# Sixteen-head attention inside a four-layer kernel: queries and keys projected by feature and spread by DMA, other PSUM banks for scores and maxima

### What is the reference?

```python
x = x + attn_a(layernorm(x))         # router, top 128 of 512 tokens, mirrored rows
x = x + experts(layernorm(x))        # 8 experts of 128 -> 512 -> 128, one per token
h = layernorm(x)                     # x: 16 rows of 512 tokens of 128 features
q, k, v = split(h @ w_qkv.T)         # 16 heads of 8 features
q, k = rope(q), rope(k)              # y * cos + rotate_half(y) * sin
p = softmax(q @ k.T / sqrt(8))       # for each row and head: 512 x 512
x = x + (p @ v) @ w_out.T
x = x + experts(layernorm(x))
```

### Which lines change?

Queries and keys are projected with features on partitions, once plain and once with the halves of each head swapped (four 512-column float32 matmuls a row), so that the rotation is two whole multiplications and a sum. GpSimd splits the result into three bf16 parts; they are written to DRAM and read back by 24 DMAs a row into the six slots of `q_t` and `k_t`, which now have three buffers each. The turning matmuls and the copies of ACT and DVE behind them are gone. Values are projected apart, four 128-column matmuls, and ACT writes them to the value tile. `values` runs on all 512 columns at once instead of two halves. The maxima tiles have two banks instead of three, the scores three instead of two. The pipeline starts one row later, the maxima matmul takes 48 lines of a slot instead of 64, and small work of the other stages is placed at other steps.

```diff
...
+    kept = [[dram(f"kept{n}{k}", (P, 3, L), BF16) for k in range(2)] for n in range(2)]
...
-                rot1 = sb("rot1", [P, TPB, H, DH], to=own)
-                rot2 = sb("rot2", [P, TPB, H, DH], to=own)
-                qk = [sb(f"qk{k}", [P, TPB * H, DH], to=own) for k in range(2)]
-                rest = sb("rest", [P, TPB * H, DH], to=own)
-
-                stack = [[sb(f"stack{n}{k}", [P, TPB * H, SLOT], BF16, to=own) for k in range(2)] for n in range(2)]
+                wide = sb("wide", [P, 2, TPB, D], to=own)
+                turn_t = [sb(f"turn_t{k}", [P, L], to=own) for k in range(2)]
+                wp = sb("wp", [P, 2, 2, D], to=own)
+                raw_t = [[sb(f"raw_t{k}{n}", [P, L], to=own) for n in range(2)] for k in range(2)]
+                by_cos, by_sin, rest = ([sb(f"{m}{k}", [P, L], to=own) for k in range(2)] for m in ("by_cos", "by_sin", "rest"))
+                parts = [sb(f"parts{k}", [P, PARTS, L], BF16, to=own) for k in range(2)]
                 tables = table_memory(1, own)
-                q_t = [sb(f"q_t{k}", [P, PAIRS, L], BF16, to=own) for k in range(2)]
-                k_t = [sb(f"k_t{k}", [P, PAIRS, L], BF16, to=own) for k in range(2)]
+                q_t = [sb(f"q_t{k}", [P, PAIRS, L], BF16, to=own) for k in range(3)]
+                k_t = [sb(f"k_t{k}", [P, PAIRS, L], BF16, to=own) for k in range(3)]
...
-                p_s = [ps(f"p_s{k}", [P, L], to=own) for k in range(2)]
-                p_max = [ps(f"p_max{k}", [P, L], to=own) for k in range(3)]
+                p_s = [ps(f"p_s{k}", [P, L], to=own) for k in range(3)]
+                p_max = [ps(f"p_max{k}", [P, L], to=own) for k in range(2)]
...
-                    return p_max[n % 8 % 3]
+                    return p_max[n % 2]
...
+                def rotate_and_split(e, o, b, k):
+
+                    e.wait_ge(turn_ready, 2)
+                    e.wait_ge(proj_ready, PROJ * b + 2 * k + 2)
+                    o.mark(e.tensor_tensor(by_cos[k][:], raw_t[k][0][:], turn_t[0][:], ALU.mult))
+                    o.run(e.tensor_tensor(by_sin[k][:], raw_t[k][1][:], turn_t[1][:], ALU.mult))
+                    o.run(e.tensor_tensor(rest[k][:], by_cos[k][:], by_sin[k][:], ALU.add))
+                    need(e, parts_out[k], 16 * b)
+                    o.run(e.tensor_copy(parts[k][:, 0, :], rest[k][:]))
+                    o.run(e.tensor_tensor(rest[k][:], rest[k][:], parts[k][:, 0, :], ALU.subtract))
+                    o.run(e.tensor_copy(parts[k][:, 1, :], rest[k][:]))
+                    o.run(e.tensor_tensor(rest[k][:], rest[k][:], parts[k][:, 1, :], ALU.subtract))
+                    o.run(e.tensor_copy(parts[k][:, 2, :], rest[k][:]))
+                    e.sem_inc(parts_ready[k], 1)
...
+                        def spread(b, k):
+
+                            hold(sp, parts_ready[k], b + 1, passed)
+                            hold(sp, rows_set, 2 * min(b + 1, 3), passed)
+                            hold(sp, s_done, GH * STEPS * (b - 2), passed)
+                            to = (q_t, k_t)[k][b % 3]
+                            order = ((0, 0, 0, 1, 1, 2), (0, 1, 2, 0, 1, 0))[k]
+                            hold(sp, rows_in[k], 192 * (b - 1), passed)
+                            sp.dma_start(kept[b % 2][k], parts[k][:]).then_inc(parts_out[k], 16)
+                            hold(sp, parts_out[k], 16 * (b + 1), passed)
+                            kept_rows = kept[b % 2][k].rearrange("(a g d) s t -> a s d g t", a=2, d=DH)
+                            for a in range(2):
+                                for n in range(6):
+                                    at = a * SLOT + n * DH
+                                    sp.dma_start(to[at:at + DH, :, :], kept_rows[a, order[n]]).then_inc(rows_in[k], 16)
...
-                        def keys(b, par, g):
-
-                            dve.wait_ge(keyT_done, PAIRS * b + g + 1)
-                            need(dve, s_done, last_score(b - 2, g))
-                            dve.tensor_copy(k_t[par][:, g, :], p_ab[:, 0:L]).then_inc(key_ready, 1)
...
+                        def projected(b, i):
+
+                            act.wait_ge(proj_done, PROJ * b + i + 1)
+                            if i == 4:
+                                act.wait_ge(val_set, 6)
+                                need(act, o_done, STEPS * (b - 2))
+                                act.activation(by_head(val[b % 3])[:, :, :, 0:DH],
+                                               p_b[:].rearrange("p (j h d) -> p j h d", j=TPB, d=DH), ACT.Copy)\
+                                   .then_inc(proj_ready, 1)
+                                return
+                            k = i // 2
+                            if b == 1 and k == 1:
+                                act.wait_ge(rot_step0, 3)
+                            elif b:
+                                act.wait_ge(rot_step, 2 * ROT_STEPS * (b - 1) - (0 if k or b == 1 else ROT_STEPS) + 3)
+                            act.activation(raw_t[k][i % 2][:], p_b[:], ACT.Copy).then_inc(proj_ready, 1)
...
-                            act.activation(prob[s % 2][:, k, :], p_s[k % 2][:], ACT.Exp, scale=SCALE)\
-                               .then_inc(p_ready[k % 2], 1)
+                            act.activation(prob[s % 2][:, k, :], p_s[(GH * STEPS * b + GH * s + k) % 3][:], ACT.Exp, scale=SCALE)\
+                               .then_inc(p_ready, 1)
...
+                            n = GH * STEPS * b + GH * s + k
+                            need(pe, p_ready, n - 2)
                             rows = slot(h % 2)
-                            pe.matmul(p_s[k % 2][:], k_t[par][rows, h // 2, t * P:(t + 1) * P], q_t[par][rows, h // 2, :],
+                            pe.matmul(p_s[n % 3][:], k_t[b % 3][rows, h // 2, t * P:(t + 1) * P], q_t[b % 3][rows, h // 2, :],
                                       start=True, stop=True).then_inc(s_done, 1)
 
-                        def values(b, par, s, part):
+                        def values(b, par, s):
 
                             g, t = s // TPB, s % TPB
-                            if part == 0:
-                                for k in range(2):
-                                    pe.wait_ge(p_ready[k], 2 * STEPS * b + 2 * s + 2)
-                                if s == 0:
-                                    pe.wait_ge(val_ready, b + 1)
-                                if t == 0:
-                                    need(pe, o_ready, NG * b + g)
-                            cols = slice(part * L // 2, (part + 1) * L // 2)
+                            pe.wait_ge(p_ready, GH * STEPS * b + GH * s + GH)
+                            if s == 0:
+                                pe.wait_ge(proj_ready, PROJ * b + PROJ)
+                            if t == 0:
+                                need(pe, o_ready, NG * b + g)
                             for j in range(GH):
                                 at = (t * H + GH * g + j) * NV
-                                last = pe.matmul(p_o[VW * j:VW * (j + 1), cols], val[par][:, at:at + VW],
-                                                 prob[s % 2][:, j, cols],
-                                                 start=(t == 0 and part == 0), stop=(t == TPB - 1 and part == 1))
-                            if part:
-                                last.then_inc(o_done, 1)
-
-                        def turn_pair(b, par, g):
-
-                            if g == 0:
-                                pe.wait_ge(stack_ready, b + 1)
-                            for k, to in enumerate((p_bb, p_ab)):
-                                shared("ba"[k], ((query_ready, key_ready)[k], PAIRS * b + g + 1))
-                                for j in range(TPB):
-                                    last = pe.transpose(to[:, j * P:(j + 1) * P],
-                                                        stack[par][k][:, j * H + 2 * g:j * H + 2 * g + 2, :]
-                                                        .rearrange("p h s -> p (h s)"), identb[:])
-                                last.then_inc((queryT_done, keyT_done)[k], 1)
-
-                        def maxima(b, par, n):
+                                last = pe.matmul(p_o[VW * j:VW * (j + 1), :], val[b % 3][:, at:at + VW],
+                                                 prob[s % 2][:, j, :],
+                                                 start=(t == 0), stop=(t == TPB - 1))
+                            last.then_inc(o_done, 1)
...
+                            need(pe, max_read, H * TPB * b + n - 1)
+                            rows = slice(a * SLOT, a * SLOT + MROW)
+                            pe.matmul(max_bank(n)[:], q_t[b % 3][rows, g, j * P:(j + 1) * P], k_t[b % 3][rows, g, :],
...
+                        def project(b, i):
+
+                            shared("b", (proj_ready, PROJ * b + i + 1))
+                            if i == 4:
+                                for j in range(TPB):
```

(103 more changed lines are left out.)

155 lines of the change are left out of this document (57 added, 98 removed).

### What does the profiler show before the change?

One profiled execution on the slowest core, in us unless ns is written; L12 is line 12 of the kernel. 1 busy time (PEld: TensorE's weight loads), 2 busy tenths in 40 slices (PEclk: granted clock), 3 DMA queues, 4 the chain that ended last, 5 costly groups with the idle time before them and its releaser, 6 DMA issues. The chain is left out here.

```text
span 1524.8 us, 38838 instructions
## 1 busy us (share of the span) xinstructions
PE 1269.6 (83%) x11175; PEld 713.7 (47%) x11176; DVE 1190.7 (78%) x3507; ACT 952.3 (62%) x2115; POOL 707.4 (46%) x821
## 2 busy tenths in 40 slices
PE   5145289992699999999999999999999998819997
PEld 4135279981233334433333433433343343319997
DVE  6898256655899999989989989989989995136664
ACT  4257245550138877777777777787777787605554
POOL 3227635555532462653553563563563422144554
PEclk8655589995569999999999999999999999959999
DMA  8022423321000000000000000000000000023332
GB/s 235 0 88 93 124 85 102 103 83 37 1 2 16 16 17 2 30 31 2 30 31 2 30 31 2 30 31 5 26 24 13 13 23 23 1 70 102 102 103 68
DMA packets 59953, 69.65 MB, mean 46 GB/s; under 512 B 8939, under 2 KB 49188, under 8 KB 59812
## 3 DMA queue, kind: packets, MB, share of 16 engines
q1 hardware_dynamic: 47808, 40.50, 9.4%
q0 software_dynamic: 10752, 26.30, 5.2%
q10 hardware_dynamic: 1252, 1.08, 0.3%
HBM read 36.57 MB, written 30.49 MB: 44 GB/s over the span
## 5 line engine op out<-in xcount | busy, mean ns | idle before, releaser
L1124 DVE TENSOR_REDUCE neg<-p_max 128x1 f32<-128x512 f32 x1024 | 677.2, 679 | 71.3 <-PE p_max L1368 67.8
L1262 ACT ACTIVATE prob<-p_s 128x512 f32<-128x512 f32 x1024 | 591.0, 606 | 200.5 <-PE p_s L1326 189.7
L1368 PE MATMUL p_max<-k_t,q_t 64*128 64x512 bf16 x1024 | 372.6, 400 | 29.4 <-DVE neg L1124 26.1
L1326 PE MATMUL p_s<-q_t,k_t 64*128 64x512 bf16 x1024 | 374.0, 388 | 5.8 <-ACT prob L1262 5.4
L1342 PE MATMUL p_o<-prob,val 128*32 128x256 f32 x4096 | 328.5, 392 | 8.4 <-ACT o_t L1268 7.8
L781 ACT ACTIVATE hid<-p_hid,pack 128x128 f32<-128x128 f32 x576 | 164.6, 368 | 176.1 <-PE p_hid L741 176.1
L1368 PEld LDWEIGHTS p_max<-k_t,q_t 64*128 64x128 bf16 x1024 | 84.0, 94 | 309.2 <-DVE neg L1124 179.9
L1022 POOL TENSOR_SCALAR x_h<-image,n_scale,n_bias 128x128 f32<-128x128 f32 x64 | 28.0, 452 | 366.8 <-DVE n_bias L110 366.8
L750 PE MATMUL p_res<-w_sb,hid 128*128 x1152 | 154.7, 277 | 1.1 <-DVE res L708 1.1
L741 PE MATMUL p_hid<-xn_t,w_blk 128*128 128x128 f32 x1152 | 155.3, 279 | 0.0
L696 DVE COPY w_blk<-w_sb 128x512 f32 x144 | 61.6, 428 | 119.7 <-PE p_hid L741 84.0
(11 more groups left out here) (230 smaller groups left out, 1825.6 us busy)
## 6 DMA issues: line engine op xcount, KB each, us to landing
x_blk<-sorted SPq DMA_DIRECT2D x144, 128.5 KB, 2.0
xb<-x SPq DMA_DIRECT2D x16, 256.0 KB, 3.1
xr<-x SPq DMA_DIRECT2D x16, 256.0 KB, 2.8
q_t<-neg_t SPq DMA_DIRECT2D x192, 4.0 KB
sorted<-pads SPq DMA_DIRECT2D x2, 1028.0 KB, 7.0
w_sb<-in_L_ffn_W_dram SPq DMA_DIRECT2D x1, 2048.0 KB, 10.4
x<-res,x_ids POOLq DMA_INDIRECT x72, 2.3
out_dram<-res,x_ids POOLq DMA_INDIRECT x72, 2.3
```

Of the source, the lines that this page charges most:

```text
L1124: dve.tensor_reduce(neg[:, j, 2 * g + a:2 * g + a + 1], max_bank(n)[:], AX.X, ALU.max, negate=True)\
L1262: act.activation(prob[s % 2][:, k, :], p_s[k % 2][:], ACT.Exp, scale=SCALE)\
L1326: pe.matmul(p_s[k % 2][:], k_t[par][rows, h // 2, t * P:(t + 1) * P], q_t[par][rows, h // 2, :], start=True, stop=True).then_inc(s_done, 1)
L1368: pe.matmul(max_bank(n)[:], q_t[par][slot(a), g, j * P:(j + 1) * P], k_t[par][slot(a), g, :], start=True, stop=True).then_inc(max_done, 1)
```

### How long did it take before?

| | before |
|---|---|
| time, median of 3 | 1533.68 us (1526.39 to 1533.81) |
| profiled execution, time / span | 1526.58 us / 1524.8 us |
| PE, PEld busy in the span | 1269.6 us (83%), 713.7 us (47%) |
| DVE, ACT, POOL busy in the span | 1190.7 us (78%), 952.3 us (62%), 707.4 us (46%) |
| 1024 maxima of DVE, L1124 | 677.2 us, 679 ns each |
| 1024 exponentials of ACT, L1262 | 591.0 us, 606 ns each |
| granted PE clock, mean | 0.892 |

### What was expected?

The prediction took DVE to set the pace in the attention; near 2 us a row, 32 us over 17 passes, plus 6 us at the end gave 1533.7 - 38 = 1496 us, 8 times in 10 between 1450 and 1560.

### Did it help?

Change in run time: +5.9%.

The changed kernel took 1626.11 us, median of 5 runs (1614.5 to 1629.76); the kernel before, run beside it, 1533.56 us. The ratio is 1.0593, with a 95% interval from 1.0545 to 1.0642. The profiled execution took 1615.11 us with a span of 1613.4 us; before, 1526.58 and 1524.8 us.

The account below looks back on a forecast made before the run.

Parts of the forecast that it names:

- the sum over a row: Attention row: 3.3 us of DVE copies removed less about 1.5 us of waiting, near 2 us a row, 32 us over 17 passes.
- The copies of keys are gone, 3.3 us a row less of DVE.: Attention, DVE: removing the copies of keys, 23.4 us in 7.1 rows, takes 3.3 us a row off DVE.
- PE has room, and what counts is whether it hands a tile over in time.: Attention, PE: loses turning matmuls, 6.3 us a row; projections give back 1 to 2 us; timely maxima tiles matter.
- Two maxima banks and the longer values block cost 1 to 2 us a row of DVE waiting.: Attention: PE only two tiles (1.36 us of DVE) ahead, with a longer values block; DVE waits 1 to 2 us more a row.
- The values product becomes one long block.: Attention, PE: the values product, about 0.64 us for a half, becomes one block of 1.1 to 1.3 us.
- The parts arrive late: Row b + 2's parts miss their row: with 5 us waiting each pass, about 1580 us; chance of slower overall 0.26.
- The end of the attention is 6 us shorter.: End of attention, no maxima left: three score banks let ACT run closer, saving 6 us by estimate.

### Why was the prediction wrong?

The forecast was 1496 us, faster; measured were 1626 us, 5.9% slower than before. The range, 1450 to 1560 us, did not hold it. The step that failed is the sum over a row: it took 3.3 us of key copies off DVE, charged 1.5 us for the banks and the values block, and put three things at nothing: what GpSimd's new timing does to the rest of DVE's work, the clock, and the later start. A row, counted from its first maxima tile to the next row's, was to be 2 us shorter; it became 5 us longer, from 56.7 to 61.7 us. Of the 88.6 us between the two spans 68.0 lie in the rows after the first, 7.2 in the first and 20.8 ahead of it; 7.4 came back at the end.

**The main cause** is a meeting of two engines that the prediction never looked for. The new order of work puts GpSimd's rotation of the keys into the middle of a row, where DVE copies four token numbers and splits the negated maxima. These small operations end with GpSimd's instructions, within 40 ns: the copy takes 1.2 us and not 0.16, the first cast 0.72 and not 0.17, and the first subtraction up to 0.93 and not 0.18. DVE is then late with the maxima tiles, PE stands for 2.2 us without a free bank, and after that its granted clock falls from 1.00 to 0.5 (1.2 instead of 2.4 GHz) for 10 us of most rows. With GpSimd's rotation cut to a 64th from the fourth row on, and nothing else, the kernel took 1559.9 us, 1.0196 times the kernel before instead of 1.0593: two thirds of the loss. There PE's longest wait for a maxima bank was 0.6 us, and the rows after the first lost 13.3 us instead of 68.0. With GpSimd untouched and a part of DVE's small operations moved to later steps, it took 1.0453 times; there the copy and the first cast still met GpSimd, and PE still stopped for 1.6 us. The kernel before had the copy's meeting too, 1.1 us in seven of its rows, and their clock stayed at 1.00; two rows between them without it were 0.4 us shorter. In the changed kernel copy and cast stand close together, and the 1.6 us that they take longer are the difference between a stop of 2.2 us and one of 0.6.

**Most of it is the clock.** In the changed kernel rows with a mean clock of 0.97, 0.92 and 0.87 took 59.1, 61.7 and 63.8 us. A mean of 0.97 over 59.1 us is (1 - 0.97) x 2 x 59.1 = 3.5 us at 0.5, one of 0.87 over 63.8 us is 16.6 us: 4.7 us of row for 13.1 us at half clock, 0.36 us each. So a row with the clock up would take about 57.8 us, an estimate, and of the 5.0 us that a row of 61.7 us has over one of 56.7 us before, some 3.6 to 3.9 are the clock and the rest is the stop and the banks.

**The copies of keys are gone, 3.3 us a row less of DVE.** They were gone, but the sum left out what came back. DVE was busy 51.2 us a row after the change and 52.0 before. The copy of token numbers, the first cast and the two subtractions took 42.4 us in 569 maxima, 4.8 us a row, and 24.0 us in 631, 2.4 us a row, before. With GpSimd's rotation cut to a 64th DVE's busy time was 48.2 us a row: the predicted saving of DVE was there, under the loss. The row took 55.7 us at full clock, 1 us less than before and not 2.

**PE has room, and what counts is whether it hands a tile over in time.** The first half is true (PE's busy time fell from 54.2 to about 50 us in a row with a clock of 0.97) and misled: nothing was said of the clock, which in the kernel before stood at 1.00 in every steady row. Putting the freed PE work back did not hold it up: with the 64 turning matmuls of a row back, unread, the kernel took 1.0831 times the time before, with 17.1 us of most rows at half clock. It is the stop that the fall follows.

**Two maxima banks and the longer values block cost 1 to 2 us a row of DVE waiting.** Too low. With GpSimd's rotation cut to a 64th DVE waited 60.1 us in 400 for maxima tiles, 8.5 us a row, where the kernel before has 4.3: over 4 us more, and that took most of the saving of DVE. What the row lost by the banks alone was smaller: in the kernel before, two maxima banks and three score banks made rows 57.5 instead of 56.6 us, with 45.6 instead of 30.4 us of such waiting in 400, and the kernel 1.6% slower; 10 us of that is its first row (60.5 against 50.1), at half clock. With the banks of before put back in the changed kernel it still took 1.0493 times the time before, so they are not the first cause; there the first row took 54.6 us against 57.3.

**The values product becomes one long block.** It did, and its share was not seen: in halves again, the kernel took 1.0584 times the time before, the same within its interval.

**The parts arrive late:** this was the way in which the prediction thought it might be slower. In the steady rows of the changed kernel they did not. PE waited for them once, 29.7 us, ahead of the first maxima tile, and that trip is in the start, 20.8 us longer than before: nearly a quarter of the 88.6 us, and the sum had no term for it. With the 24 DMAs a row cut from 64 KB to 1 KB the time was the same (1.0596). But the slack is small: with the rotation of the keys some 8 us later, the copy and the subtractions were short and PE waited for DMAs at the seam of rows instead, another small operation of DVE met GpSimd (0.80 instead of 0.16 us), the clock fell both at the seam and in mid-row, and the kernel took 1.0571 times the time before.

**The end of the attention is 6 us shorter.** It was 7.4 us shorter from the last maxima tile to the end of the span, but the reason given, the third score bank, is not shown as the whole of it: with only the banks of the change in the kernel before the end was 0.4 us shorter, and with the banks of before in the changed kernel it was still 4.3 us shorter. That the number fits is in part luck.

What stays open: the run with GpSimd's rotation cut to a 64th also made the parts ready earlier. In the changed kernel no steady row waited for them, so this cannot be its gain there, but how fast the whole kernel would be without the meeting, and with the keys still in time, was not measured. In that run the clock still fell in six of twelve steady rows, with PE busy for 2.6 of the 4 us ahead and no gap over 0.6 us; whether the turning matmuls would have held it up there, where the long stop is gone, was not tried.

### What carries over to other kernels?

When work moves to another time on GpSimd, look at what DVE does at that time, its smallest SBUF operations first: an operation of 0.16 us took 1.2 us, while reductions from PSUM ran beside it unharmed. When DVE feeds banks back to PE, price a stop of PE by the clock as well as by its length: a stop of 2.2 us was followed by 10 us at half clock, worth some 3.6 us of row by the estimate above. Less busy time on every engine is no forecast of less time; find for each place in the row which engine is let go last.

### What did the runs show of the hardware that was not expected?

- Every fall of the granted clock in the steady rows of the changed kernel followed a stop of PE: in the 4 us ahead of it PE was busy for 0.7 to 2.0 us. The kernel before had 3.2 us of PE or more in each of the 28 stretches of 4 us from 900 to 1012 us, and its clock stayed at 1.00. A lighter stretch went either way: with GpSimd's rotation cut to a 64th, PE was busy for 2.5 to 2.6 of 4 us at its lightest in each steady row, and the clock fell in six of twelve.
- More work of PE elsewhere in the row did not prevent the fall: putting 6.3 us a row of PE work back made the time at half clock longer, 17.1 us in most rows instead of 10.2.
- The copy, the cast and the subtraction of DVE that were looked at here, all between SBUF tiles, ended 20 to 40 ns after the GpSimd instruction that they met.
- The first row of the maxima runs at half clock in all these kernels. There the banks of the change cost the kernel before 10.4 us (60.5 against 50.1), ten times the 0.9 us of a row at full clock; in the changed kernel they cost 2.7 us in that row (57.3 against 54.6).
